# The first stage of a transformer block: shift and scale summed by output column, x loaded whole, V's projection after the stage

## The edit

The weights of shift and scale are laid out transposed, in 16 pieces of 512 KB: piece 2k holds the shift and 2k + 1 the scale of the feature tile k, with the output feature on the partition. TensorE spreads silu(c) along the partitions into a PSUM tile once; VectorE then makes each column of 128 values with one multiply-and-sum over 1024 elements. No group sums, no products with ones and no column copies are left. All of x is loaded first and its statistics are taken in one chain; the steps go tile by tile, own and other half in turn, with ScalarE reading each transpose from PSUM. GpSimd makes the low parts of the first two weights; VectorE splits V's, and does scale and shift and the low part of the last two steps. V's own half (24 products) leaves the stage, so that all 48 of V's lie behind it, and the first scores are covered by 24 products where it was 20. The next pair's weights are loaded after the stage's splits.

```diff
-FIRST_COVER = 20
+FIRST_COVER = 24
...
-HALF_UNITS = ((0, 1, 3), (2,))
+HALF_UNITS = ((0, 1), (2,))
...
-MOD_GROUPS = ((0, 1, 2, 3), (4, 5), (6, 7))
-GROUP_PIECES = (range(0, 8), range(8, 12), range(12, 16))
...
+FIRST_STEPS = (*((half, k) for k in range(KT - 1) for half in (OWN_HALF, OTHER_HALF)), (OTHER_HALF, KT - 1), (OWN_HALF, KT - 1))
+AFFINE_DVE = 2
+AFFINE_ACT = len(FIRST_STEPS) - AFFINE_DVE
+EARLY_PIECES = 2 * KT
+V_BEHIND = 8
+V_SPLIT_BEHIND = 12
+WARM_UPS = 12
+
+
+FIRST_ORDER = (2, 0, 1, 3, 4)
+FIRST_V = (3, 4)
+FIRST_V_SPLIT = 12
 
...
-            return [(n, V0 + 1, 0, ZMM)]
+            return [(n, V0, 0, ZMM), (n, V0 + 1, 0, FIRST_V_SPLIT)]
         unit, part = divmod(slot - 1, 3)
-        return [(1, unit, 8 * part, 8 * part + 8)] if unit < QK else []
+        ahead = [(1, unit, 8 * part, 8 * part + 8)] if unit < QK else []
+        return [(n, V0 + 1, FIRST_V_SPLIT, ZMM)] + ahead if slot == 1 else ahead
...
+            load_x(range(1))
             sp.dma_start(c_in[:, :], c).then_inc(c_loaded, 16)
...
-            load_x(OWN_HALF)
+            load_x(range(1, TT))
             load_w(0, 0)
-            for i in GROUP_PIECES[0]:
+            load_w(0, 1)
+            for i in range(V_BEHIND):
                 load_early(i)
-            load_w(0, 1)
             sp.dma_start(first_v_in, wqkv[0, 2, :, :, :]).then_inc(first_v_loaded, 16)
-            load_x(OTHER_HALF)
-            for group in (1, 2):
-                for i in GROUP_PIECES[group]:
-                    load_early(i)
+            for i in range(V_BEHIND, EARLY_PIECES):
+                load_early(i)
+
+            sp.wait_ge(w_ready, 3)
             load_w(1, 0)
-            load_w(1, 1)
-
-            sp.wait_ge(mod_ready, 2 * len(MOD_GROUPS))
             load_late(0, LATE_SLOTS[0])
             load_late(0, LATE_SLOTS[1])
+            load_w(1, 1)
             swap_q(0)
 
...
-            for i in range(len(FIRST_STEPS) - 1):
+            def first_w_lo(part, source):
+                pool.wait_ge(whi_done, part + 1)
+
+                pool.wait_ge(w_ready, part)
+                pool.tensor_tensor(out=W[1][:, part, :, :], in0=source, in1=W[0][:, part, :, :].bitcast(F32),
+                                   op=ALU.subtract).then_inc(w_ready, 1)
+
+            first_w_lo(0, W_in[:, 0, :, :])
+
+            pool.wait_ge(xnorm_dve, OWN - NORM_ACT)
+            first_w_lo(1, W_in[:, 1, :, :])
+            for i in range(AFFINE_ACT):
...
                 pool.wait_ge(lnhi_done, i + 1)
                 pool.tensor_tensor(out=h_half(1, i), in0=affine[:, i % 4, :], in1=h_half(0, i).bitcast(F32),
                                    op=ALU.subtract).then_inc(lnlo_done, 1)
+
+            pool.wait_ge(w_ready, 3)
...
-            def early_columns(group):
-
-                pe.wait_ge(early_sum, KT * (group + 1))
-                if group:
-
-                    pe.wait_ge(mod_ready, 2 * group)
-                for i in range(2 * len(MOD_GROUPS[group])):
-                    last = pe.matmul(psPV[:, i:i + 1], early_acc[group][:, i * P:(i + 1) * P], ones[:, 0:1], start=True,
-                                     stop=True)
-                last.then_inc(early_cols, 1)
-
...
+            def spread_silu():
+
+                for k in range(KT):
+                    last = pe.matmul(silu_rows[:, k * P:(k + 1) * P], c_silu[:, k:k + 1].broadcast_to([P, P]), identf[:, :],
+                                     start=True, stop=True)
+                last.then_inc(silu_spread, 1)
...
+            def tile_transposes(i):
+
+                half, k = FIRST_STEPS[i]
+                if i < 2:
                     pe.wait_ge(xnorm_act, NORM_ACT * (half + 1))
                     pe.wait_ge(xnorm_dve, (OWN - NORM_ACT) * (half + 1))
+                else:
+                    pe.wait_ge(lnaff_done, i - 1)
                 for t in range(OWN):
-                    last = pe.transpose(psT[k % 2][:, t * P:(t + 1) * P], xn[:, half * OWN + t, k * P:(k + 1) * P],
+                    last = pe.transpose(psT[i % 2][:, t * P:(t + 1) * P], xn[:, half * OWN + t, k * P:(k + 1) * P],
                                         identf[:, :])
                 last.then_inc(lnt_done, 1)
...
-            for k in range(KT):
-                own_transposes(k)
-            pe.wait_ge(early_sum, KT - 3)
+            pe.wait_ge(silu_ready, 1)
+            spread_silu()
             pe.wait_ge(whi_done, 1)
-            warm_up(WARM_UP)
-            early_columns(0)
+            warm_up(WARM_UPS)
+            tile_transposes(0)
+            tile_transposes(1)
             for i in range(len(FIRST_STEPS)):
                 first_projection(i, HIS_FIRST)
-                for k in TRANSPOSES_BEHIND.get(i, ()):
-                    other_transposes(k)
-                first_projection(i, LO_SECOND)
-                if i in COLUMNS_BEHIND:
-                    early_columns(COLUMNS_BEHIND[i])
+                if i + 2 < len(FIRST_STEPS):
+                    tile_transposes(i + 2)
+                if i:
+                    first_projection(i - 1, LO_SECOND)
+            first_projection(len(FIRST_STEPS) - 1, LO_SECOND)
...
+            for part in range(2):
+                act.wait_ge(w_in[part], 16)
+                first_w_hi(part, W_in[:, part, :, :])
             normalize_rows(OWN_HALF)
...
+            normalize_rows(OTHER_HALF)
...
+                act.wait_ge(early_sum, 2 * k + 2)
+                act.wait_ge(lnt_done, i + 1)
+                add, scale = mod_cols[:, COL[SA], k:k + 1], mod_cols[:, COL[CA], k:k + 1]
+                if i < AFFINE_ACT:
+                    if i >= 4:
+
+                        act.wait_ge(lnlo_done, i - 3)
+                    act.activation(affine[:, i % 4, :], psT[i % 2][:, :], ACT.Identity, bias=add, scale=scale
+                                   ).then_inc(lnaff_done, 1)
+                    act.wait_ge(lnaff_done, i + 1)
+                    act.activation(h_half(0, i), affine[:, i % 4, :], ACT.Copy).then_inc(lnhi_done, 1)
                 else:
-                    act.wait_ge(lnt_done, KT + k + 1)
-                if i >= 4:
-
-                    act.wait_ge(lnlo_done, i - 3)
-                source = raw_half(k) if half == OWN_HALF else psT[k % 2][:, :]
-                act.activation(affine[:, i % 4, :], source, ACT.Identity,
-                               bias=mod_cols[:, COL[SA], k:k + 1], scale=mod_cols[:, COL[CA], k:k + 1]
-                               ).then_inc(lnaff_done, 1)
-                act.wait_ge(lnaff_done, i + 1)
-                act.activation(h_half(0, i), affine[:, i % 4, :], ACT.Copy).then_inc(lnhi_done, 1)
-            for unit in range(QK):
+
+                    act.wait_ge(lnaff_dve, i - AFFINE_ACT + 1)
+                    act.activation(h_half(0, i), affine[:, i % 4, :], ACT.Copy).then_inc(lnhi_done, 1)
+            for unit in order_of(0)[:QK]:
                 qk_hi(0, unit)
-            copy_z(0, V0)
...
+            def row_sums(t):
+                dve.wait_ge(x_loaded[t], 16)
+                for part in range(2):
+                    last = dve.bn_stats(st[:, t, 2 * part:2 * part + 2, :].rearrange("p a c -> p (a c)"),
+                                        xn[:, t, part * HALF:(part + 1) * HALF])
+                last.then_inc(bn_done, 1)
...
-                first = (i - GROUP_PIECES[group][0]) * rows
+                column = mod_cols[:, COL[(SA, CA)[i % 2]], i // 2:i // 2 + 1]
+                w = early_w[i % EARLY_RING][:, :]
                 dve.wait_ge(early_loaded[i % EARLY_RING], 16 * (i // EARLY_RING + 1))
...
+                dve.tensor_tensor_reduce(w, w, silu_rows[:, :], 1.0, float(i % 2), ALU.mult, ALU.add, column
+                                         ).then_inc(early_sum, 1)
+
+            row_sums(0)
...
+            for t in range(1, TT):
+                row_sums(t)
+            dve.wait_ge(bn_done, TT)
+            norm_statistics(dve, stat_step, TT, st[:, :, :, :], dm[:, :, :], mean[:, :], rstd[:, :], var[:, :], hvar[:, :],
+                            rtmp[:, :])
+            dve.scalar_tensor_tensor(out=shift[:, :], in0=mean[:, :], scalar=-1.0, in1=rstd[:, :], op0=ALU.mult,
+                                     op1=ALU.mult).then_inc(stats_ready, 1)
+
+            dve.wait_ge(stats_ready, 1)
             norm_rows(OWN_HALF)
-            dve.wait_ge(silu_ready, 1)
-            for i in GROUP_PIECES[0]:
+            dve.wait_ge(silu_spread, 1)
+            for i in range(2):
                 early_piece(i)
-            first_w_lo(0, W_in[:, 0, :, :])
-            first_w_lo(1, W_in[:, 1, :, :])
+            norm_rows(OTHER_HALF)
+            for i in range(2, V_SPLIT_BEHIND):
+                early_piece(i)
+
+
+            dve.wait_ge(lnt_done, 4)
+            dve.wait_ge(first_v_loaded, 16)
+            dve.tensor_copy(W[0][:, 2, :, :], first_v_in).then_inc(whi_done, 1)
+            for i in range(V_SPLIT_BEHIND, EARLY_PIECES):
+                early_piece(i)
+
```

(172 more changed lines are left out.)

26 lines of the change are left out of this document (removed).

## The computation

```python
mod = (silu(c) @ wmod).reshape(4, 6, 1, 1024)        # c: 4 x 1024, wmod: 1024 x 6144
sa, ca, ga, sb, cb, gb = (mod[:, i] for i in range(6))
h = layernorm(x) * (1 + ca) + sa                     # shift sa and scale ca, one value per feature
q, k, v = h @ Wq.T, h @ Wk.T, h @ Wv.T               # then causal attention of 16 heads
x = x + ga * (attention(q, k, v) @ Wo.T + bo)        # then a second, feed-forward half of the block
```

## The kernel as it stood

| What | us |
|---|---|
| time, median of 3 runs (lowest, highest) | 549.08 (548.14, 549.41) |
| profiled execution: its time, its span | 547.57, 545.8 |
| TensorE busy in the span | 497.0 |
| VectorE, ScalarE, GpSimd busy in the span | 406.6, 272.8, 107.0 |
| VectorE's row statistics, mean of 512 columns | 0.678 |
| VectorE's chain of small steps behind the statistics, from 12.62 to 16.35 | 3.7 |
| ScalarE, 128x512 from PSUM: scale and shift, then high part | 0.768, 0.632 |
| Swap of Q's halves: issued, both landed | from 73.97, about 3.4 later |

### Profiler output for the unedited kernel

One profiled execution on the slowest core, in us unless ns is written; L12 is line 12 of the kernel. 1 busy time (PEld: TensorE's weight loads), 2 busy tenths in 40 slices (PEclk: granted clock), 3 DMA queues, 4 the chain that ended last, 5 costly groups with the idle time before them and its releaser, 6 DMA issues. The chain is left out here.

```text
span 545.8 us, 7404 instructions; the slowest of 8 cores (542.9 to 545.8 us)
## 1 busy us (share of the span) xinstructions
PE 497.0 (91%) x2680; PEld 417.8 (77%) x2680; DVE 406.6 (75%) x724; ACT 272.8 (50%) x507; POOL 107.0 (20%) x60
## 2 busy tenths in 40 slices
PE   0577799999999999999998999999997999999995
PEld 0465678778887877887786888888875877898995
DVE  5999558957865985885698578577788686995753
ACT  1557667645564744565554446555439436331220
POOL 1035642111100201111030111101007900001110
PEclk9979889999999999999998999999998899999998
DMA  7996223811612242160335609021846051000011
GB/s 226 344 341 205 74 67 105 218 40 40 181 51 78 90 142 77 62 172 15 102 118 129 179 25 272 15 77 43 276 145 214 1 175 39 1 1 40 5 67 44
DMA packets 16291, 61.33 MB, mean 112 GB/s; under 512 B 2304, under 2 KB 2688, under 8 KB 15232
## 3 DMA queue, kind: packets, MB, share of 16 engines
q1 hardware_dynamic: 16256, 60.87, 36.1%
HBM read 54.57 MB, written 2.10 MB: 104 GB/s over the span
## 5 line engine op out<-in xcount | busy, mean ns | idle before, releaser
L623 PE MATMUL psX<-hT_hi,W_hi 128*128 128x512 f32 x280 | 114.3, 408 | 0.0
L623 PE MATMUL psX<-hT_lo,W_hi 128*128 128x512 f32 x280 | 110.6, 395 | 0.0
L623 PE MATMUL psX<-hT_hi,W_lo 128*128 128x512 f32 x280 | 110.6, 395 | 0.0
L522 POOL TENSOR_TENSOR W_lo<-W_in,W_hi 128x1024 fp32r<-128x1024 f32 x21 | 51.3, 2446 | 249.9 <-ACT W_hi L912 249.9
L838 ACT ACTIVATE PT_hi<-psT 128x512 fp32r<-128x512 f32 (+1 forms) x96 | 47.3, 526 | 60.3 <-PE psT L588 59.9
L623 PEld LDWEIGHTS psX<-hT_hi,W_lo 128*128 128x128 f32 x280 | 52.9, 189 | 11.1
L1027 DVE TENSOR_SCALAR Pb<-Pb,rinv 128x256 f32<-128x256 f32 (+1 forms) x64 | 61.2, 956 | 0.3
L623 PEld LDWEIGHTS psX<-hT_lo,W_hi 128*128 128x128 f32 x280 | 53.3, 190 | 9.1
L623 PEld LDWEIGHTS psX<-hT_hi,W_hi 128*128 128x128 f32 x280 | 53.1, 190 | 9.0
L1035 DVE TENSOR_TENSOR PT_lo<-psT,PT_hi 128x512 fp32r<-128x512 f32 (+1 forms) x96 | 54.3, 591 | 3.7 <-ACT PT_hi L838 3.4
L588 PE MATMUL psT<-identf,Pb 128*128 128x128 f32 x320 | 48.5, 281 | 4.9 <-DVE PT_lo L1035 4.9
(11 more groups left out here) (266 smaller groups left out, 1014.9 us busy)
## 6 DMA issues: line engine op xcount, KB each, us to landing
late_w<-in_wlate SPq DMA_DIRECT2D x32, 512.0 KB, 5.0
W_in<-in_wqkv SPq DMA_DIRECT2D x23, 512.0 KB, 3.4
early_w<-in_wearly SPq DMA_DIRECT2D x16, 512.0 KB, 18.1
Ww_in<-in_w SPq DMA_DIRECT2D x4, 1160.0 KB, 8.9
xn<-in_x SPq DMA_DIRECT2D x8, 512.0 KB, 13.1
Qx<-Qs SPq DMA_DIRECT2D x16, 256.0 KB, 3.9
Wo_in<-in_wo SPq DMA_DIRECT2D x4, 1024.0 KB, 8.6
xt<-in_x SPq DMA_DIRECT2D x4, 512.0 KB, 4.6
```

The costliest lines, as they stand in the source:

```text
L522: pool.tensor_tensor(out=W[1][:, part, :, :], in0=W_in[:, n % 2, :, :], in1=W[0][:, part, :, :].bitcast(F32), op=ALU.subtract).then_inc(w_ ...
L623: last = pe.matmul(out, weight, moving, start=i == 0, stop=i == ZMM - 1)
```

## Forecast, written ahead of the run

The prediction took weight loads and VectorE's chain to bound the first stage. First scores 16.0 us earlier, less 4.6 us for V's 20 products moved behind them, give 11.4 us gained: 537.7 us, range 532.5 to 543.5.

## Measured

The edit saved 1.5% of the run time.

The changed kernel takes 541.0 us (median), against 548.89 for the kernel before in the same comparison: a ratio of 0.9854, 95% interval 0.9835 to 0.9874, or 7.9 us less. The forecast was 537.7 us, with a range from 532.5 to 543.5.

A forecast was written before the change was run, and what follows sets the result against it.

The forecast's parts named there:

- The weights loaded by about 47 us, VectorE's sums at their end near 48: First stage: 27 weight loads end at about 47 us with the start; VectorE's sixteen sums of about 1.2 us end at 48.
- The end of the stage at 55 us: First stage: V's split and the last two tiles add 6 to 7 us, ending it at about 55 instead of 73.5.
- Scores 7.3 us behind the stage, with V's 24 products as cover: After the stage: K's and Q's copies and the swap need 7.3 us, V's products cover 5.5; scores start at about 62.3.
- Twenty more products behind the first scores, 4.6 us: Behind the first scores: 24 of V's products are left where 4 were, 20 more, costing 4.6 us.
- The rival, sums slowed by GpSimd as before: First stage: GpSimd slows the new sums, stage ends near 72, time about 554.5 us; chance of slower 0.07.

## Looking back

### Why the direction was right, and the gain 3.5 us smaller than forecast

**The main cause of the measured gain.** The kernel became 7.9 us faster (541.0 after 548.89) because the sums for shift and scale no longer take turns with GpSimd's subtractions. The old sums read two operands from SBUF, and a sum over 512 columns took 0.61 us alone and 1.31 beside GpSimd. The new one reads silu(c) from PSUM, covers 1024 elements in 1.216 us in the mean beside the same subtractions, and the last one ended at 49.1 us instead of 62.2 (each on its kernel's slowest core). A run that only moved this operand to SBUF shows it: the same sum then took 2.093 us and the kernel 556.05 instead of 541.0, more than before the change. In that run the last sum ended about as late as before the change (63.3 us in the median of the cores, 63.5 before), and the last product of the stage started at 69.7, against 58.5 in the changed kernel and 73.8 before. So 11.2 of the 15.3 us that the stage gained hang on the place of the operand. The other 4.1 come from the rest of the change (the order of loads and steps, V's own half behind the stage), which loses 7.5 us again between the stage and the first context product, so that by itself it is no gain. The clock has a part in the 15.3 us too: in the kernel before, TensorE's granted clock on the slowest core was 0.50 (the lower of its two levels, 1.2 GHz) from 65.2 to 71.0 us, behind 2.27 us of waiting for the last sum, and after the change it was 1.00 (2.4 GHz) from 40 us to the end of the stage; no run shows what that alone is worth. The Trainium skill, "SBUF — State Buffer", section "Who interferes with whom", states that a VectorE instruction with two SBUF inputs contends with a GpSimd instruction that reads SBUF, and one with at most one SBUF input, outside the two-port modes, doesn't. The trace agrees: 1.216 us in the mean with one SBUF input, 2.093 with two, and 1.21 with two where GpSimd was idle.

**The weights loaded by about 47 us, VectorE's sums at their end near 48.** Nearly right. A sum was priced at 1.2 us and took 1.216. The last piece of the weights landed at 47.5 to 49.6 us, and the sums ended at 48.7 to 50.9 (median 49.9).

**The end of the stage at 55 us.** This is the step that failed. The prediction followed VectorE's chain to 48 us and added 6 to 7 us for V's split and the last two tiles. Measured, the last product of the stage started at 58.5. VectorE was not the limit: on the slowest core it was done with its sums and V's split by 50.3 us, and waited 4.06 us for TensorE's transposes (1.2 to 4.1 on the eight cores). TensorE was, from the first step on. It worked without a gap from 36 to 50 us and needed 3.2 us for a tile (nine products and eight transposes), so its eight tiles from 31.5 us on could not end before 57. Two things pushed its chain back. GpSimd's low part of Q's weights, moved there by the change, held one step of VectorE's statistics for 2.06 us (2.23 instead of 0.17). And the granted clock was 0.50 for the first tile, which took 5.2 us. With the first of these taken away the stage's last product started at 56.7 us. With more warm-up products, five cores ran the first tile at the full clock, and their stage took 25.3 us from its first product to the start of its last instead of 26.3 to 27.1. With both taken away it started at 56.4, and there VectorE did set the end: it waited for no transposes, its sums ended at 50.9, as the last weights came at 49.5 (medians), and 5.5 us of work followed. So some 2.1 us of the miss are TensorE's chain, which the forecast left out, and some 1.4 its own path, on which the weights came later than 47.

**Scores 7.3 us behind the stage, with V's 24 products as cover.** Nearly right: 7.8 us after the start of the last product, 1.95 of them idle. The 7.3 us stood on no row. The swap of Q's halves in it takes 4.3 us from its first issue to its second landing in both kernels (73.97 to 78.24 before, 62.06 to 66.31 after); the about 3.4 us in the table of the kernel before is the middle of the two halves' own times, 3.1 and 3.7.

**Twenty more products behind the first scores, 4.6 us.** Right at the full clock, and too small on three cores. From the first scores to those of the third step 4.23 us passed before; after, 8.8 on a core at the full clock, 4.6 more, and 10.4 on the cores whose clock fell to 0.50 behind the idle time, 6.2 more. These were the slowest three of the profiled execution, so that the fall, which the prediction did not have, cost that execution some 1.6 us (an estimate: 6.2 less 4.6).

**The rival, sums slowed by GpSimd as before.** It did not come about. The run with the operand in SBUF was such a kernel, and took 556.05 us where the forecast for this case was 554.5. That the two are so near is in part luck: the stage's last product started at 69.7 us and not near 72, and the swap of Q's halves, which landed after 4.6 to 7.0 us on five cores, took the difference back.

**Why an earlier stage alone would not have given the 3.5 us.** Leaving out GpSimd's subtraction that held VectorE up (a part of Q's weights is then missing from the result) and running more warm-up products brought the last product to 56.4 us, and the kernel took 542.66, not less. The next pair's loads, which the change puts behind V's split, were issued some 6 us before the swap of Q's halves, which then landed after up to 8.9 us instead of 3.1 to 3.7, and TensorE stood idle for up to 7.2 us. In the changed kernel itself they had just landed, the last at 61.5 us on the slowest core, when the swap was issued at 62.1. With these loads moved up as well the swap took 3.1 to 3.7 us on all cores and the kernel 537.99 in one execution; with the loads moved up alone it stayed at 540.80. That 537.99 is so near the forecast of 537.7 is no sign that its steps were right: the stage still ended at 56.4 us and not at 55. The Trainium skill, "DMA: Bandwidth & Descriptors", section "Two DMAs through the same engine are not ordered", says that within one queue of one DMA engine descriptors start in order but are pipelined. That fits a swap that waits behind earlier loads, though no run here separates this from plain sharing of the engines.

What stays open: why the clock fell behind the same idle time on some cores and not on others, what each of the other parts of the change is worth alone, and what the swap's slow landing added in the run with the operand in SBUF.

### What to carry to other kernels

When an engine's work becomes faster, forecast each engine's own chain through the stage, in its new order and at the clock that the first products get, and take the latest; here a sum was priced well (1.2 us for 1.216), and TensorE's eight tiles of 3.2 us, which were not summed, set the end. Look at where the second operand of a VectorE instruction lies when GpSimd works beside it. And when a stage ends earlier, look for the transfer that its end issues, and what is then still in flight.

### What the runs showed of the hardware that was not expected

- A step of VectorE on only 128x8 values took 2.23 us, since it met a GpSimd subtraction of 2.41 us; with that subtraction left out it took 0.17. The Trainium skill, "SBUF — State Buffer", section "Who interferes with whom", counts `tensor_scalar`, which this step is, among the operations that can take the port pair shared with GpSimd when their operands allow it, and says that the one that issues later blocks for the whole of the other's instruction. The trace agrees: the subtraction began at 20.56 us and ended at 22.97, the step began at 20.77 and ended at 23.00.
- The swap of two times 256 KB within SBUF took 3.1 to 3.7 us a half when the loads ahead of it had landed, and up to 8.9 behind 2 MB of loads issued some 6 us earlier; one of these loads landed 13.4 us after its issue.
- After about 2 us without work ahead of the first scores, the same on all cores, the granted clock fell to 0.50 on three of eight cores, and TensorE's way from the first to the third scores took 10.4 us there instead of 8.8.
